# Writing out the first stage of a transformer block and placing the first projections between its super tiles

**Profile.** One profiled execution on the slowest core, in us unless ns is written; L12 is line 12 of the kernel. 1 busy time (PEld: TensorE's weight loads), 2 busy tenths in 40 slices (PEclk: granted clock), 3 DMA queues, 4 the chain that ended last, 5 costly groups with the idle time before them and its releaser, 6 DMA issues. The chain is left out here.

```text
span 1129.5 us, 27904 instructions
## 1 busy us (share of the span) xinstructions
PE 1054.8 (93%) x9640; PEld 865.6 (77%) x9641; DVE 595.5 (53%) x2182; ACT 547.8 (48%) x1751; POOL 439.9 (39%) x385
## 2 busy tenths in 40 slices
PE   4987998999999899789999999999998999999998
PEld 4965666666666665468888888888886888888887
DVE  6658777666676767723333333333332444544444
ACT  3445988889898889622222222222222223333222
POOL 8022888445454446835246161724601111011110
PEclk9988999999999999889999999999998999999999
DMA  8453333101010003133040404223001110111110
GB/s 261 149 192 126 112 116 114 23 10 30 2 31 9 23 17 100 39 141 140 28 140 28 141 27 142 99 68 139 28 15 47 57 54 27 35 54 56 56 37 19
DMA packets 53612, 82.76 MB, mean 73 GB/s; under 512 B 6032, under 2 KB 43024, under 8 KB 53264
## 3 DMA queue, kind: packets, MB, share of 16 engines
q1 hardware_dynamic: 39696, 43.80, 12.6%
q0 software_dynamic: 9600, 33.56, 8.6%
q10 hardware_dynamic: 4224, 4.19, 1.1%
HBM read 48.51 MB, written 26.74 MB: 67 GB/s over the span
## 5 line engine op out<-in xcount | busy, mean ns | idle before, releaser
L1196 PE MATMUL bank<-weights,fxh 128*128 x608 | 168.3, 399 | 1.3 <-DVE fxl L1248 1.2
L1352 PE MATMUL bank<-exh,weights 128*128 128x512 f32 x512 | 158.9, 392 | 2.9 <-PEq L1084 2.9
L922 DVE CUSTOM_DVE_ANT_0 wraw<-bank,mask 128x128 f32<-128x128 f32 x512 | 118.1, 286 | 49.6 <-PE bank L615 39.7
L1196 PEld LDWEIGHTS bank<-weights,fxh 128*128 128x128 f32 x608 | 112.7, 190 | 23.3 <-issue 1.8
L1334 POOL DMA_INDIRECT gat<-yg_rows,slot x32 | 30.4, 950 | 244.0 <-DVE acc L1414 202.7
L1253 DVE TENSOR_TENSOR hs<-sl,bank 128x512 f32<-128x512 f32 x76 | 52.3, 688 | 137.4 <-ACT sl L1120 137.3
L1120 ACT ACTIVATE sl<-bank 128x512 f32<-128x512 f32 x76 | 45.5, 599 | 147.1 <-PE bank L1196 147.1
L1215 PE MATMUL bank<-weights,hth 128*128 x608 | 113.6, 288 | 2.2 <-DVE htl L1260 2.2
L1014 ACT COPY xts<-bank 128x512 f32<-128x512 f32 (+1 forms) x160 | 89.8, 561 | 52.4 <-PE bank L626 50.8
L1352 PEld LDWEIGHTS bank<-exh,weights 128*128 128x128 f32 x512 | 96.3, 189 | 22.8 <-issue 3.0
L432 POOL TENSOR_TENSOR wraw<-wraw,fs 128x512 f32<-128x512 f32 (+1 forms) x80 | 80.1, 1001 | 85.4 <-DVE fs L944 68.3
(11 more groups left out here) (230 smaller groups left out, 2331.9 us busy)
## 6 DMA issues: line engine op xcount, KB each, us to landing
st<-in_w_t POOLq DMA_DIRECT2D x21, 1024.0 KB, 7.9
vs<-v SPq DMA_DIRECT2D x64, 96.0 KB, 2.3
xg_rows<-zrow SPq DMA_DIRECT2D x1, 4864.0 KB, 17.8
xin<-xg_rows SPq DMA_DIRECT2D x38, 128.0 KB, 2.1
yg_rows<-ysb SPq DMA_DIRECT2D x38, 128.0 KB, 1.7
acc<-in_x SPq DMA_DIRECT2D x8, 512.0 KB, 5.2
xn_rows<-xn_t ACTq DMA_DIRECT2D x8, 512.0 KB, 3.8
xn_cols<-xnt SPq DMA_DIRECT2D x1, 4096.0 KB, 11.9
```

The costliest lines, as they stand in the source:

```text
L922: ins = V.tensor_tensor_reduce(sub[k % 2][:, c, :], bank[c][:, 0:P], mask[:, 0 if t == 0 else 1, :], -HD ** -0.5, 3.0e38, ALU.add, ALU.min ...
L1196: last_ = T.matmul(bank[2 * q + ab][:], st_[:, k, :], wt[:, bass.ds(par, 1), k, ab, 512 * q:512 * q + 512].rearrange("p o f -> p (o f)"), ...
L1352: last_ = T.matmul(bank[2 * (c % 2) + ab][:], wt[:, B0, k, ab, P * c:P * c + P], xs[:, k, :], start=(n == 0), stop=(n == 3 * KD - 1))
```

**Starting point.**

| what | value |
|---|---|
| time, median of 3 runs | 1126.91 us (1125.61 to 1133.13) |
| the profiled execution: time, span | 1131.32 us, 1129.5 us |
| PE, DVE, ACT, POOL busy over the span | 93%, 53%, 48%, 39% |
| first transposes, last logits end | 10.50 us, 56.35 us |
| first piece starts, last piece ends | 56.73 us, 73.1 us |
| first scores of the attention (L615) | 73.82 us |
| PE busy from 20 to 40 us, from 40 to 60 us | 19.64 us, 19.62 us |
| DVE, ACT, POOL busy from 40 to 60 us | 9.51, 6.27, 0.00 us |
| DVE's sum of one super tile (L731), ACT's copy of 128x512 (L974) | 1.2 us, 0.59 us |
| POOL's subtraction of 128x512 (L416) | 1.27 us |

**Reference program.**

```python
xn = layernorm(x)                                   # x: 4096 tokens x 256
Q, K, V = xn @ wq, xn @ wk, xn @ wv                 # 16 heads of 16
local = window_attention(Q, K, V, window=64)
GQ = xn @ wgq                                       # 8 heads of 16
GK, GV = pool64(xn @ wgk), pool64(xn @ wgv)         # means over 64 tokens: 64 latents
rem = causal_attention(GQ, GK, GV) @ r_out_w
gl, gr = sigmoid(<Q, gate_local_w>), sigmoid(<Q, gate_remote_w>)   # per head
attn = (gl * local + gr * rem) @ w_out
logits = xn @ Wr.T                                  # routing: expert 0 and the best of 1..7
out = x + attn + sum_e gates[:, e] * ((silu(xn @ W1[e].T) * (xn @ W3[e].T)) @ W2[e].T)
```

**Change tried.** SyncE loads the second super tile ahead of the weights. The loop of the first stage is written out. ScalarE makes only the copies into `xnt`, and TensorE reads the columns for the logits from there. GpSimd adds the two halves of each chunk of 64 columns, then of 32 and of 16; VectorE reduces the eighths of all super tiles at the end. The gate weights' transposes go into super tile 3, piece 0 and the gate weights' matmuls into 4, and two pieces each into 5, 6 and 7, on banks 6 and 7 in turn. Pieces 7 and 8 and the pooled products come after the last logits. VectorE and ScalarE evacuate the pieces in their loops over the super tiles.

```diff
@@ SyncE
-                        if s == 0:
+                        if s == 1:
                             sp.dma_start(wrt[:], wr_t.rearrange("(k p) e -> p k e", p=P)).then_inc(m["w_in"], 16)
...
@@ GpSimd
-                    g.wait_ge(m["xt_act"], NS)
+                    for s_ in range(NS):
+                        g.wait_ge(m["xt_act"], s_ + 1)
+                        part = xnt[:, :, W + SW * s_:W + SW * s_ + SW].rearrange("p k (n c) -> p k n c", n=2 * SUP)
+                        for c_, to in ((32, half1[:]), (16, half2[:]), (8, eighth[:, :, 2 * SUP * s_:2 * SUP * s_ + 2 * SUP, :])):
+                            ins = G.tensor_tensor(to, part[:, :, :, 0:c_], part[:, :, :, c_:2 * c_], ALU.add)
+                            part = to
+                            if c_ > 8:
+                                ch.link(ins)
+                        ins.then_inc(m["xt_pool"], 1)
                     split(1)
@@ TensorE
+                    def first_piece(p):
+
+                        if p == 0:
+                            pe.wait_ge(m["wprep"], 1)
+                            pe.wait_ge(m["x_lo"], 2)
+                        if p == 1:
+                            pe.wait_ge(m["wg_sb"], 1)
+                        if p >= 2:
+                            if p - 2 in PA:
+                                pe.wait_ge(m["proj_a"], pa_before(p - 2) + 1)
+                            else:
+                                pe.wait_ge(m["proj_d"], pd_before(p - 2) + 1)
+                        project(p, bank[7 - p % 2]).then_inc(m["proj_ps"], 1)
+
+                    def turned(s):
...
+                        if s == 0:
+                            pe.wait_ge(m["w_in"], 16 * 11)
+                        else:
+                            logits(s - 1)
+                        if s == 3:
                             for g2 in range(2):
                                 for k in range(KD):
                                     last_ = T.transpose(bank[6][:, D * g2 + P * k:D * g2 + P * k + P], wraw[:, k, P * g2:P * g2 + P], ident[:])
                             last_.then_inc(m["wqt_ps"], 1)
...
+                        if s == 4:
+                            first_piece(0)
                             pe.wait_ge(m["wqt_sb"], 1)
                             pe.wait_ge(m["gmats"], 1)
                             for k in range(KD):
                                 for g2 in range(2):
                                     last_ = T.matmul(bank[6][:, 2 * H * k:2 * H * k + 2 * H], wqt[:, g2, P * k:P * k + P], gw[:, g2, :], start=(g2 == 0), stop=(g2 == 1))
                             last_.then_inc(m["wg_ps"], 1)
...
+                        if s > 4:
+                            first_piece(2 * s - 9)
+                            first_piece(2 * s - 8)
+
+                    for s in range(NS):
+                        turned(s)
+                    logits(NS - 1)
+                    first_piece(7)
+                    first_piece(8)
+                    pe.wait_ge(m["pooled"], 1)
...
@@ VectorE, after the normalizing of super tile s
+                        if s == 5:
+                            v.wait_ge(m["wg_ps"], 1)
...
+                        if s > 4:
+                            p = (0, 1, 3)[s - 5]
+                            take_piece(None, 0, p, bank[7 - p % 2])
...
+                    v.wait_ge(m["xt_pool"], NS)
+                    ch.link(V.tensor_reduce(pool_t[:, :, 0, :], eighth[:], AX.X, ALU.add))
@@ ScalarE
-                        A.copy(xts[s % 2][:, 0, :], bank[4 * (s % 2)][:])
-                        A.copy(xts[s % 2][:, 1, :], bank[4 * (s % 2) + 1][:])
...
+                    for s in range(NS):
+                        turned(None, s)
+                        if s == 4:
+                            a.wait_ge(m["wqt_ps"], 1)
+                            A.copy(wqt0[:], bank[6][:]).then_inc(m["wqt_sb"], 1)
+                        if s in (6, 7):
+                            a.wait_ge(m["gmats"], 1)
+                            p = 2 * s - 10
+                            take_piece(None, 0, p, bank[7 - p % 2])
+                    for p in range(FV, NPC):
+                        take_piece(None, 0, p, bank[7 - p % 2])
```

More of the change, by code:

```diff
@@ L101, in moe_block @@
         xin = [sb(f"xin{j}", [P, D]) for j in range(2)]
-        names = """consts early w_in bn rcp_d x_norm_t xt_ps xt_dve xt_act lg_ps lg_sb rstd_a rstd_d wprep pool_zero
+        names = """consts early w_in bn rcp_d x_norm_t xt_ps xt_pool xt_act lg_ps lg_sb rstd_a rstd_d wprep pool_zero
             pooled zero_out rt_exp rt_oh rt_pre rt_done gk_ps gk_done gmats wqt_ps wqt_sb wg_ps wg_sb x_hi x_lo half
@@ L165, in moe_block @@
             seen = lambda t: NH if 2 * t + 2 <= NH else NL
-            xts = [xts0[:], qt[:, 1, 0]]
+            cols = lambda k, c, n: xnt[:, k, W + c:W + c + n]
             gqt = sa("gqt", [P, 2, SW])
@@ L169, in moe_block @@
             vs = sa("vs", [P, 2 * SUP, H // 2, 3, HD])
-            wqt = xts0[:, 0, :].rearrange("p (g d) -> p g d", g=2)
+            wqt0 = sa("wqt", [P, 2 * D])
+            half1 = sa("half1", [P, KD, 2 * SUP, 32])
+            half2 = sa("half2", [P, KD, 2 * SUP, 16])
+            eighth = sa("eighth", [P, KD, NL, 8])
+            wqt = wqt0[:].rearrange("p (g d) -> p g d", g=2)
             mx = [sa(f"mx{j}", [P, 4]) for j in range(2)]
@@ L501, in _, with logits @@
                     pe.wait_ge(m["early"], 1)
[L503 to L507, removed]
+                    def logits(s):
+                        pe.wait_ge(m["xt_act"], s + 1)
+                        if s > 1:
+                            pe.wait_ge(m["lg_sb"], s - 1)
                         for t in range(SUP):
                             for k in range(KD):
-                                last_ = T.matmul(bank[2 + s % 2][:, E * t:E * t + E], xts[s % 2][:, k, P * t:P * t + P], wrt[:, k, :],
+                                last_ = T.matmul(bank[2 + s % 2][:, E * t:E * t + E], cols(k, SW * s + P * t, P), wrt[:, k, :],
                                                  start=(k == 0), stop=(k == KD - 1))
                         last_.then_inc(m["lg_ps"], 1)
[L514 to L530, removed]
                     def three(dst, stat_h, stat_l, mov_h, mov_l, ks):
@@ L547, in project @@
                                      lambda k: wh[:, k, VC:VC + D + 2 * H], lambda k: wl[:, k, VC:VC + D + 2 * H], ks)
[L550 to L556, removed]
+                    def first_piece(p):
[11 more added lines that the diff above has]
+                    def turned(s):
+                        pe.wait_ge(m["x_norm_t"], s + 1)
+                        if s > 1:
+                            pe.wait_ge(m["xt_act"], s - 1)
+                        for k in range(KD):
+                            for t in range(SUP):
+                                last_ = T.transpose(bank[4 * (s % 2) + k][:, P * t:P * t + P], xn_t[s % 2][:, t, P * k:P * k + P], ident[:])
+                        last_.then_inc(m["xt_ps"], 1)
+                        if s == 0:
[3 more added lines that the diff above has]
+                        if s == 3:
                             for g2 in range(2):
@@ L577, in _ @@
                             last_.then_inc(m["wg_ps"], 1)
[L578 to L584, removed]
+                        if s > 4:
[7 more added lines that the diff above has]
+                    pe.wait_ge(m["pooled"], 1)
+                    for k in range(KD):
+                        T.matmul(bank[5][:, 0:NL], wraw[:, k, 3 * D + P:3 * D + 2 * P], pool_t[:, k, 0, :], start=(k == 0), stop=(k == KD - 1))
+                    for k in range(KD):
+                        T.matmul(bank[5][:, 256:256 + P], pool_t[:, k, :, :].rearrange("p a n -> p (a n)"),
+                                 wraw[:, k, 3 * D + 2 * P:3 * D + 3 * P], start=(k == 0), stop=(k == KD - 1))
+                    for k in range(KD):
+                        last_ = T.matmul(bank[5][:, 384:384 + P], pool4[:, k, :, :].rearrange("p a n -> p (a n)"),
+                                         wraw[:, k, 3 * D + 2 * P:3 * D + 3 * P], start=(k == 0), stop=(k == KD - 1))
+                    last_.then_inc(m["gk_ps"], 1)
+                    pe.wait_ge(m["lg_sb"], NS)
                     pe.wait_ge(m["gk_done"], 1)
@@ L722, in moments @@
                         ins.then_inc(m["rstd_d"], 1)
[L724 to L731, removed]
                     def logits(it, s):
@@ L741, in normalize @@
                         await_(v, xn_out[s % 2], it, 16, 16 * (s // 2))
+                        if s > 1:
+                            v.wait_ge(m["xt_ps"], s - 1)
                         if it is not None:
@@ L751, in normalize @@
                             moments(it, s + 1)
-                        if it is not None or s:
-                            turned(it, s - 1)
                         if it is not None or s > 1:
@@ L757, in _ @@
                     moments(None, 0)
```

(55 more changed lines are left out.)

**Predicted.** TensorE was taken to set the pace where the change acts. Terms -2 - 1 + 4 - 7 = -6 us put first scores near 68 instead of 73.8 us; forecast 1121 us, 1113 to 1130 us in 8 of 10 cases.

**After the run.** Change in run time: -0.48%.

The changed kernel takes 1124.0 us (median of 20 runs, 1118.46 to 1129.49) against 1130.95 us of the kernel before (median of 20 runs, 1124.91 to 1133.83). The ratio is 0.9952, with a 95% interval of 0.9936 to 0.9968: 0.48% of 1131 us, so about 5.4 us (3.6 to 7.2 us). The profiled execution took 1122.29 us with a span of 1120.5 us; its first scores start at 65.15 us instead of 73.82 us, 8.67 us earlier. From there to the end both profiled executions take the same: 1129.5 - 73.82 = 1055.7 us before, 1120.5 - 65.15 = 1055.4 us after. So the difference between the two profiles lies before the first scores.

A forecast was written before the change was run, and what follows sets the result against it.

The forecast's parts named there:

- The second super tile loads first: Start of the first stage: super tile 1 loads before the weights, transposes about 2 us earlier up to super tile 4.
- Moving VectorE's sums to GpSimd has no price: First stage: dropping two ScalarE copies and VectorE's 1.2 us reduction only frees engines that already wait; no cost was counted.
- The pooled products behind the last piece: End of the first stage: pooled products and VectorE's 2.5 us on them, hidden before, now come last, about +4 us.
- the waits between pieces: Between the projection pieces: about 1 us of waits goes, VectorE's 0.7 us with the gate weights among it.
- The clock, -7 us: Super tiles from 4 on: early pieces raise TensorE's clock about 10 us sooner in the order, about -7 us.
- the pieces between would be cheaper too: Among super tiles 4 to 7: pieces there also get cheaper at the faster clock, within the -7 us.
- transposes and logits alone never raise it: First stage: transposes and logits alone never raised the clock in 35 us; five microseconds of pieces did.
- The clock falls back between the pieces: Thin matmuls between pieces lower the clock; pieces 2 to 8 run at half speed, about 8 us more, near 1131 us.
- The rest follows the first scores: After the first stage: what follows the first scores moves along with their start, near 68 instead of 73.8 us.

**Why the prediction was right in its sum, and where its steps missed.**

The prediction said 1121 us (1113 to 1130 us), about 6 us less than the 1126.91 us then known of the kernel before; measured were 1124.0 us and a ratio of 0.9952, about 5.4 us less. The main mechanism was forecast; that the sum came out within 1 us is in part luck, since a price that was put at nothing and one that was put too high offset each other.

The main cause of the gain is TensorE's clock: the projection pieces, put between the super tiles, raise it in the middle of the first stage, and the transposes and logits after that take about half the time. In the kernel before, transposes took 1.95 us and logits 3.42 us through all eight super tiles. After the change transposes take about 1.05 us and logits 1.85 us from super tile 5 or 6 on. With all pieces and the gate weights' matmuls put back behind the last logits, and everything else of the change kept, they stayed at 1.95 and 3.42 us, the first scores came at 75.21 us instead of 65.15 us, and the time was 1.0048 (1.0022 to 1.0073) of the kernel before. With the pieces still behind the last logits and matmuls that nobody reads in their place, the transposes went to 1.04 us again, and 12.2 us of added work moved the first scores by only 2.69 us. So most of it is the matmuls' effect on the clock; some 1.3 us of what the added work paid back is a wait for VectorE that it filled.

Term by term, the prediction against one profile of the kernel before and two of the changed kernel. The first scores came at 73.82 us before and at 65.15 and 68.02 us after, 8.67 and 5.80 us earlier; the forecast was near 68 us:

- *The second super tile loads first, about 2 us up to super tile 4.* The start was there: transposes of super tile 1 at 14.52 us instead of 17.02 us, of super tile 3 3.16 us earlier (24.54 against 27.70 us). At super tile 4 only 0.9 us was left (31.84 against 32.73 us): 1.1 us went to the gate weights' transposes, which now stand there, and 1.19 us to a new wait. With the load order alone undone the transposes of super tile 1 began at 16.94 us again, piece 0 started 2.76 us later, the clock rose later too, and the time was 1.0047 (1.0030 to 1.0064) of the kernel before; the traces do not account for all of that difference in time.
- *Moving VectorE's sums to GpSimd has no price, because only engines that wait are concerned.* This step failed. GpSimd's additions slow VectorE: four products of 8 columns went from 0.63 to 3.26 us, a super tile's normalization from 1.38 to 4.05 us, and TensorE waited 1.19 us for it before super tile 4. With the sums back on VectorE these were 0.63 and 1.38 us, the wait was gone, and the first scores came 6.5 us earlier. About 2 us of that is the sums' (1.0 us at super tile 4, 0.95 us of a wait for the pooled columns at the end); most of the rest is the clock, which rose at about 33 us in that profile. The kernel took 1116.88 us, 0.9924 (0.9893 to 0.9955) of the kernel before, against 0.9952 (0.9936 to 0.9968) for the change: the traces show that GpSimd's pooling held the change back, the times alone do not. The wait for the pooled columns is not for GpSimd, whose last addition ended at 57.8 us: VectorE's reduction of the eighths started only at 59.20 us, as VectorE first waited 3.18 us for the last logits, which stand ahead of it in its order.
- *The pooled products behind the last piece, +4 us; the waits between pieces, -1 us.* Piece 8 ends at 60.7 us and the scores start at 65.15 us, 4.4 us; but the products took 1.3 us in the kernel before too (62.59 to 63.85 us), and its step from the last piece to the scores 0.7 us. So the move costs 2.4 us: the term was over by 1.6 us. The waits of 0.38 us before the first piece and 0.57 us for the gate weights (0.7 us in the forecast) went, as forecast.
- *The clock, -7 us.* Transposes and logits of super tiles 5 to 7 gained 2.4 us each and the last logits 1.7 us: 9 us in the first profile, about 6.6 us in the second, in which super tile 5 was still slow. The mechanism was the one forecast, and its size lies between the two. That the pieces between would be cheaper too did not come true: 12 of their matmuls went at the slower level before, 14 in the first profile and 12 in the second. And that transposes and logits alone never raise it holds for the kernel before only: with the sums on VectorE the level rose at about 33 us, in front of the first piece.
- *The clock falls back between the pieces* was named as the way to a slower time. It did fall, once, to 0.53 at 43 to 46 us, and the six matmuls of piece 1 went at the slower level again. It cost little, since pieces 1 and 2 raised it again and it then held.
- *The rest follows the first scores.* From them to the end it was 1055.7 us before and 1055.4 and 1055.2 us after. In one other profile, with the pieces behind the last logits and the sums on VectorE, it was 1058.2 us, so this holds to about 3 us.

The Trainium skill's page "SBUF — State Buffer", section "Who interferes with whom", says that VectorE and GpSimd share one pair of ports as an exclusive lock, that `tensor_scalar` can take it, and that `tensor_reduce` never contends on this chip. The traces agree: in the changed kernel the `TENSOR_SCALAR` rows stretched from 1.38 to as much as 4.05 us beside GpSimd, and VectorE's sums kept 1.2 us wherever they ran, beside GpSimd's splitting of the weights too.

**What to carry to other kernels.**

A stage whose matmuls are thin can run at TensorE's slower level although the engine looks fully busy: compare the duration of one and the same instruction in two stretches, and put dense matmuls that are needed anyway among the thin ones. Before work is handed to GpSimd, look at what VectorE does beside it: here the reduction that was taken off VectorE had cost 1.2 us per super tile, and the additions that replaced it cost VectorE up to 2.7 us in one normalization. Products that hang on the last result of a stage want other work behind them: here they came last, and by the profiles that cost 2.4 us, which no run tried by itself.

**What the runs showed of the hardware that was not expected.**

- The moment at which the clock rises is not set by the order of the instructions alone. In the changed kernel it rose at about 39.6 us in one execution and at 48.9 us in another, with the same rows up to 39.6 us; the same twelve transposes without a wait between them were followed by logits of 2.06 us in one kernel (sums on VectorE) and of 3.42 us in another (the same, with the pieces behind the last logits). The Trainium skill's page "TensorE: Matmul & The Clock Gate", section "What's actually happening", says that the gate runs free of the kernel's start and that the point of transition varies by about 0.5 us for it. Here the point varied by 9 us between the two executions of the changed kernel: the second stayed at the slower level through the thin matmuls behind piece 0 and rose in the middle of the next two pieces.
- The column of the granted clock reads 1.00 up to its first recorded fall, also where the matmuls go at half pace: before the change it was 1.00 from 56.7 to 61.6 us, where matmuls of 512 columns followed each other every 0.43 us, and 1.00 from 64 to 68 us, where they did every 0.23 us.
- VectorE operations of 8 columns are no smaller a victim than wide ones: four took 3.26 us, about 0.8 us each, beside GpSimd's work of 0.45 to 1.3 us an instruction. With the second super tile loaded behind the weights, and nothing else undone, the same four took 1.48 us, so the size depends on where they fall.
